# Scores from three 64-row products on the two row halves of the array, in a graph-attention layer on one core

## What was changed

Three half-height products per bank.

- Scores: each chunk is made of k_high q_high + k_high q_low + k_low q_high. Each product has 64 rows. The queries 0 to 511 (bank 0) work on rows 0 to 63 of the array and the queries 512 to 1023 (bank 1) on rows 64 to 127; a chunk has six matmuls instead of four.
- Projection: one plain fp32 matmul per half from x itself, each on 64 rows, instead of two fp32r matmuls per half from the split x. The rounding and splitting of x and of the weights go, on ScalarE, VectorE and GpSimd.
- q and k of one half lie on different row halves and are rounded and split together, by one 128 x 512 instruction per half on each of ScalarE and VectorE, instead of two of 64 x 512.
- The keys (four DMAs of 128 KB per batch) are copied to the other row half; the queries (two DMAs of 256 KB) no longer are. x is loaded once per batch instead of twice.
- At the start ScalarE rounds q and k of batch 0 ahead of the first group of adj and of x_nodes; before, it rounded them between and behind these.

```diff
-            def project(batch):
-                pe.wait_ge(x_split_done, batch + 1)
-                pe.wait_ge(k_split_done, after(batch * HALVES))
+            def project(batch, par):
+                pe.wait_ge(x_landed[par], (batch - par) * 8 + 16)
+                pe.wait_ge(qk_split, after(batch * HALVES))
                 for h in range(HALVES):
-                    cols = slice(h * BANK, (h + 1) * BANK)
-                    nc.tensor.matmul(misc[:, cols], w_high[:, :], x_split[:, cols],
-                                     start=True, stop=False)
-                    nc.tensor.matmul(misc[:, cols], w_low[:, :], x_split[:, cols],
-                                     start=False, stop=True).then_inc(projected, 1)
+                    last = nc.tensor.matmul(misc[:, h * BANK:(h + 1) * BANK], w_qk[rows(h), :],
+                                            x_half[rows(h), par, :], start=True, stop=True)
+                last.then_inc(projected, 1)
...
+            def keys(own, other, par, h, j):
+                at = slice(j % HALF_K * P, (j % HALF_K + 1) * P)
+                if j // HALF_K == h:
+                    return own[rows(h), par, at]
+                return other[rows(h), par, 1 - h, at]
...
                 if u == 0:
-                    pe.wait_ge(q_doubled[par], (batch - par) * 16 + 32)
-                    pe.wait_ge(k_split_done, after(batch * HALVES + HALVES))
+                    pe.wait_ge(k_doubled[par], (batch - par) * 32 + 64)
+                    pe.wait_ge(qk_split, after(batch * HALVES + HALVES))
+                products = [(k_high, qk_high, qk_high), (k_high, qk_high, qk_low), (k_low, qk_low, qk_high)]
                 for s in range(2):
                     j = 2 * u + s
                     pe.wait_ge(exp_done, exp_count(batch, j + 1 - SCORE_BUFS))
-                    for h in range(HALVES):
-                        cols = slice(h * BANK, (h + 1) * BANK)
-                        keys = k_split[:, par, j * P:(j + 1) * P]
-                        nc.tensor.matmul(scores[s][:, cols], keys, q_high[:, par, cols],
-                                         start=True, stop=False)
-                        last = nc.tensor.matmul(scores[s][:, cols], keys, q_low[:, par, cols],
-                                                start=False, stop=True)
+                    for n, (own, other, queries) in enumerate(products):
+                        for h in range(HALVES):
+                            last = nc.tensor.matmul(scores[s][:, h * BANK:(h + 1) * BANK],
+                                                    keys(own, other, par, h, j), queries[rows(h), par, h, :],
+                                                    start=(n == 0), stop=(n == len(products) - 1))
                     last.then_inc(scores_ready, 1)
...
             act.wait_ge(w_landed, 16)
-            nc.scalar.activation(w_high[:, :], w_raw, ACT.Copy).then_inc(w_rounded, 1)
-            round_x(0)
+            round_qk(0, 0, 0)
+            round_qk(0, 0, 1)
             round_adj(0)
-            round_xn(0)
-            round_xn(1)
-            round_xn(2)
-            round_q(0, 0)
-            round_xn(3)
+            for part in range(XN_PARTS):
+                round_xn(part)
             round_adj(1)
-            round_k(0, 0)
-            round_x(1)
...
-                    if projecting and u == 0:
-                        round_q(b + HEAD + 1, 1 - par)
-                    if projecting and u == 1:
-                        round_k(b + HEAD + 1, 1 - par)
-                    if splitting and u == 3:
-                        round_x(b + HEAD + 2)
+                    if projecting and u < HALVES:
+                        round_qk(b + HEAD + 1, 1 - par, u)
...
+            def split_qk(batch, par, h):
+                dve.wait_ge(qk_rounded, batch * HALVES + (h + 1))
+                nc.vector.scalar_tensor_tensor(
+                    out=qk_low[:, par, h, :], in0=misc[:, h * BANK:(h + 1) * BANK], scalar=bias[:, h:h + 1],
+                    in1=bits(qk_high[:, par, h, :]), op0=ALU.add, op1=ALU.subtract).then_inc(qk_split, 1)
```

More of the change, by code:

```diff
@@ L65, in sem @@
             return ctx.enter_context(nc.semaphore(name))
-        weights = sb("weights", [P, P + C + 1])
-        w_raw = weights[:, 0:P]
+        weights = sb("weights", [P, P + C + HALVES])
+        w_qk = weights[:, 0:P]
         wv = weights[:, P:P + C]
[L71 to L80, removed]
+        bias = weights[:, P + C:P + C + HALVES]
+        x_half = sb("x_half", [P, 2, BANK])
+        qk_high = sb("qk_high", [P, 2, HALVES, BANK], F32R)
+        qk_low = sb("qk_low", [P, 2, HALVES, BANK], F32R)
+        k_high = sb("k_high", [P, 2, BANK], F32R)
+        k_low = sb("k_low", [P, 2, BANK], F32R)
         x_nodes = sb("x_nodes", [P, NCH, B * C])
@@ L131, in gnn_resnorm_kernel @@
         w_landed = sem("w_landed")
-        x_landed = sem("x_landed")
+        x_landed = [sem(f"x_landed{i}") for i in range(2)]
         xn_landed = [sem(f"xn_landed{i}") for i in range(4)]
         adj_landed = [sem(f"adj_landed{i}") for i in range(RAW_ADJ)]
-        q_doubled = [sem(f"q_doubled{i}") for i in range(2)]
+        k_doubled = [sem(f"k_doubled{i}") for i in range(2)]
         out_stored = sem("out_stored")
@@ L142, in gnn_resnorm_kernel @@
         mixed = sem("mixed")
-        w_rounded = sem("w_rounded")
-        x_rounded = sem("x_rounded")
         xn_rounded = sem("xn_rounded")
         adj_rounded = sem("adj_rounded")
-        q_rounded = sem("q_rounded")
-        k_rounded = sem("k_rounded")
+        qk_rounded = sem("qk_rounded")
         exp_done = sem("exp_done")
         agg_copied = sem("agg_copied")
-        w_split = sem("w_split")
         zeros_set = sem("zeros_set")
@@ L157, in gnn_resnorm_kernel @@
         xn_split = sem("xn_split")
-        q_split = sem("q_split")
-        k_split_done = sem("k_split_done")
+        qk_split = sem("qk_split")
         max_done = sem("max_done")
@@ L169, in gnn_resnorm_kernel @@
         constant_set = sem("constant_set")
-        x_split_done = sem("x_split_done")
         adj_split = sem("adj_split")
@@ L177, in gnn_resnorm_kernel @@
         XN_K = NCH // XN_PARTS
-        FROM_ONE = (k_split_done, residual_added, agg_copied, scores_ready, mixed, centered,
+        FROM_ONE = (qk_split, residual_added, agg_copied, scores_ready, mixed, centered,
                     aggregated, normalized, out_stored)
@@ L193, in ax_count, with rows @@
             return group + (1 + Y_BANKS)
+        def rows(h):
+            return slice(h * C, (h + 1) * C)
         def half_k(h):
@@ L202, in _, with load_x @@
         def _(sp):
-            def load_x(batch):
-                for half in range(2):
-                    sp.dma_start(x_raw[half * C:(half + 1) * C, :], xT[batch]).then_inc(x_landed, 16)
+            def load_x(batch, par):
+                sp.dma_start(x_half[:, par, :], xT[batch]).then_inc(x_landed[par], 16)
             def load_adj(j):
@@ L212, in load_adj, with double_k @@
                 sp.dma_start(adj_raw[:, j % RAW_ADJ, :], adjT[j]).then_inc(adj_landed[j % RAW_ADJ], 16)
[L214 to L221, removed]
+            def double_k(batch, par):
+                sp.wait_ge(qk_rounded, batch * HALVES + HALVES)
+                for h in range(HALVES):
+                    sp.dma_start(bits(k_high[rows(h), par, :]),
+                                 bits(qk_high[rows(1 - h), par, h, :])).then_inc(k_doubled[par], 16)
+                sp.wait_ge(qk_split, after(batch * HALVES + HALVES))
+                for h in range(HALVES):
+                    sp.dma_start(bits(k_low[rows(h), par, :]),
+                                 bits(qk_low[rows(1 - h), par, h, :])).then_inc(k_doubled[par], 16)
+            load_x(0, 0)
             load_adj(0)
@@ L226, in _ @@
             load_adj(1)
-            sp.wait_ge(x_split_done, 1)
-            load_x(1)
+            load_x(1, 1)
             load_adj(2)
-            double_q(0, 0)
+            double_k(0, 0)
             load_adj(3)
-            sp.wait_ge(x_split_done, 2)
-            load_x(2)
-            double_q(1, 1)
+            sp.wait_ge(projected, 1)
+            load_x(2, 0)
+            double_k(1, 1)
             load_adj(4)
             load_adj(5)
-            sp.wait_ge(x_split_done, 3)
-            load_x(3)
+            sp.wait_ge(projected, 2)
+            load_x(3, 1)
             load_adj(6)
             load_adj(7)
-            double_q(2, 0)
+            double_k(2, 0)
             def store(b):
@@ L249, in _ @@
                     b = i * 2 + par
-                    sp.wait_ge(x_split_done, b + HEAD + 2)
-                    load_x(b + HEAD + 2)
-                    double_q(b + HEAD + 1, 1 - par)
+                    sp.wait_ge(projected, b + HEAD + 1)
+                    load_x(b + HEAD + 2, par)
+                    double_k(b + HEAD + 1, 1 - par)
                     store(b)
@@ L255, in _ @@
                 if b + HEAD + 1 < B:
```

(97 more changed lines are left out.)

## The computation

```python
Q = einsum('bnc,oc->bno', x, Wq) + bq
K = einsum('bnc,oc->bno', x, Wk) + bk
V = einsum('bnc,oc->bno', x, Wv)
score = einsum('bnc,bmc->bnm', Q, K)
score = softmax(score, axis=1)            # over the queries n
score = einsum('bnm,mc->bnc', score, adj)
out = einsum('bnm,bmc->bnc', score, V)
return layernorm(x + out)
```

## Baseline

| | before |
|---|---|
| time, median of 3 runs | 210.08 us (208.92 to 212.4) |
| the three times beside which the profile stands | 208.92, 210.08 and 212.4 us |
| profiled execution, own time (span, first to last instruction) | 208.4 us |
| TensorE matmul busy (PE) | 197.3 us, 95% |
| TensorE weight loads (PEld) | 121.6 us, 58% |
| VectorE busy (DVE) | 140.6 us, 67% |
| ScalarE busy (ACT) | 123.6 us, 59% |
| GpSimd busy (POOL) | 61.1 us, 29% |
| chain that ended last, by engine | PE 88%, DVE 4%, DMA 3% |
| granted TensorE clock, in 40 slices | 9 tenths or more in nearly all; 5 and 8 in slices 3 and 4 |

### One profiled run, no edit

How to read it: one execution, slowest core, us unless ns; L and a number is a source line. 1 busy time by engine, 2 the same in 40 slices (tenths; PEclk the granted TensorE clock), 3 DMA queues, 4 the chain that set the end, 5 groups by cost and what they waited for, 6 DMA issues and landing times.

```text
span 208.4 us, 2711 instructions
## 1 busy us (share of the span) xinstructions
PE 197.3 (95%) x870; PEld 121.6 (58%) x870; DVE 140.6 (67%) x295; ACT 123.6 (59%) x193; POOL 61.1 (29%) x46
## 2 busy tenths in 40 slices
PE   7579999999999999999999999999999999999990
PEld 3158888888888855465456546544654653563540
DVE  1479174575258768967968796797889686483175
ACT  3586265763388457694966769496767736651030
POOL 0004404404404021026304901740480035007063
PEclk9958999999999999999999999999999999999996
DMA  6999616209140032200450091046006001000102
GB/s 161 341 328 207 189 42 186 78 0 254 50 94 11 0 101 50 50 3 0 153 99 0 15 213 24 0 125 127 0 3 151 0 3 50 0 3 7 44 2 101
DMA packets 5738, 17.00 MB, mean 82 GB/s; under 512 B 864, under 2 KB 1248, under 8 KB 5728
## 3 DMA queue, kind: packets, MB, share of 16 engines
q1 hardware_dynamic: 5584, 16.78, 29.5%
q10 hardware_dynamic: 144, 0.10, 0.2%
HBM read 10.58 MB, written 2.10 MB: 61 GB/s over the span
## 4 chain that ended last, share of the span: by engine, by line
PE 88%; DVE 4%; DMA 3%; issue 1%; SPq 1%; ACT 1%; POOL 1%; POOLq 0%; DVEq 0%
PE acc L328 25%; PE scores L289 16%; PE scores L291 14%; PE acc L309 7%; PE acc L311 7%; PE acc L310 7%; PE misc L341 7%; PE scores L328 3%; DMA x_nodes<-xn 3%; PE misc L273 2%; PE misc L275 2%; DVE neg_max L549 1%; DVE xn_low L584 1%; DVE x_split L578 1%; DVE stats L657 1%
## 5 line engine op out<-in xcount | busy, mean ns | idle before, releaser
L456 ACT ACTIVATE probs<-scores,neg_max 128x1024 f32<-128x1024 f32 x64 | 71.0, 1113 | 40.0 <-DVE neg_max L549 40.0
L549 DVE TENSOR_REDUCE neg_max<-scores 128x1 f32<-128x1024 f32 x64 | 75.4, 1220 | 24.6 <-PE scores L291 24.6
L328 PE MATMUL acc<-probs,ax_scaled 128*64 128x512 f32 x224 | 53.6, 603 | 0.3 <-POOL ax_scaled L702 0.3
L289 PE MATMUL scores<-q_high,k_split 128*128 128x512 f32 x128 | 52.8, 413 | 0.0
L291 PE MATMUL scores<-q_low,k_split 128*128 128x512 f32 x128 | 50.3, 393 | 0.0
L289 PEld LDWEIGHTS scores<-q_high,k_split 128*128 128x128 f32 x128 | 24.0, 187 | 22.7 <-ACT probs L456 17.6
L727 POOL TENSOR_TENSOR adj_low<-adj_raw,adj_high 128x1024 fp32r<-128x1024 f32 x7 | 16.8, 2395 | 47.1 <-ACT adj_high L445 47.1
L328 PEld LDWEIGHTS acc<-probs,ax_scaled 128*64 128x64 f32 x224 | 13.9, 136 | 25.2 <-issue 24.8
L309 PE MATMUL acc<-xn_high,adj_high 128*128 128x512 f32 x64 | 26.1, 408 | 2.5 <-DVE xn_low L584 2.5
L291 PEld LDWEIGHTS scores<-q_low,k_split 128*128 128x128 f32 x128 | 24.1, 188 | 3.8
L310 PE MATMUL acc<-xn_low,adj_high 128*128 128x512 f32 x64 | 25.9, 404 | 0.0
(11 more groups left out here) (51 smaller groups left out, 167.7 us busy)
## 6 DMA issues: line engine op xcount, KB each, us to landing
x_raw<-xT SPq DMA_DIRECT2D x16, 256.0 KB, 4.1
adj_raw<-adjT SPq DMA_DIRECT2D x8, 512.0 KB, 4.5
x_nodes<-xn SPq DMA_DIRECT2D x4, 512.0 KB, 8.0
q_high<-q_high SPq DMA_DIRECT2D x8, 256.0 KB, 3.8
q_low<-q_low SPq DMA_DIRECT2D x8, 256.0 KB, 4.0
out<-normed SPq DMA_DIRECT2D x7, 256.0 KB, 2.0
out<-y SPq DMA_DIRECT2D x2, 128.0 KB, 1.7
weights<-w_all ACTq DMA_DIRECT2D x1, 96.5 KB, 2.9
```

The costliest lines, as they stand in the source:

```text
L289: nc.tensor.matmul(scores[s][:, cols], keys, q_high[:, par, cols], start=True, stop=False)
L328: last = nc.tensor.matmul(into[s * C:(s + 1) * C, h * BANK:(h + 1) * BANK], ax_scaled[:, par, 2 * u + s, :], probs[:, par, 2 * u + s, h * ...
L456: nc.scalar.activation(probs[:, par, j, :], scores[s][:, :], ACT.Exp, bias=neg_max[:, par, j:j + 1], accum_out=sums[:, par, j:j + 1]).then ...
L549: nc.vector.tensor_reduce(neg_max[:, par, j:j + 1], scores[s][:, :], AX_X, ALU.max, negate=True).then_inc(max_done, 1)
```

## Measured

The changed kernel took 213.5 us (median of 4, 212.69 to 214.92) against 209.53 us of the kernel before in the same comparison: a ratio of 1.02, 95% interval 1.0152 to 1.0249, so about 2% slower. The profiled execution took 212.69 us by its own time, with a span of 210.5 us; the span before was 208.4 us. In the later runs on one chip the kernel before had a median of 210.91 us; the sign of the difference is sure, its size less so.

What follows compares the result with a forecast made beforehand. The prediction took TensorE to bound the kernel and summed 210.1 - 6.5 (steady batches) - 3.7 (head) + 1.5 (start) to about 201.5 us, between 196 and 211; faster by over 2% with 0.73.

Steps and rivals of the forecast that it cites:

- +1.5 us for the start: Start: ScalarE rounds q and k before the adjacency, so the first product of adj and x moves back 1 to 2 us.
- -3.7 us for the head: Head: eight score steps between long TensorE groups each give the full 0.47 us, 3.7 us together.
- -6.5 us for the steady batches: Steady batches: six batches of four steps save about 6 us, with a little more in step 0, 6.5 us.
- beside the path: Roundings, splits and loads of x: having fewer of them was given no term in the sum.
- a loop: Steady step of 3.93 us: scores, two maxima, exponentials, scores again; one chunk's matmuls in it, so 0.24 us shorter.
- The assumption on which the whole range hung: Scores: both row halves work at the same time, so a chunk costs three slots, 0.70 us, instead of four, 0.94 us.
- the rival of 240 us: Scores: halves run one after the other, six slots a chunk, 64 chunks add 30 us; slower was given 0.16.
- eight aggregation records in 1.87 us: Aggregation: its eight records on two column halves take only 1.87 us together, given as support for halves working at once.

## Looking back

### Why the prediction of 201.5 us was wrong

The forecast added up +1.5 us for the start, -3.7 us for the head and -6.5 us for the steady batches. Measured by spans were +1.3 us up to the first scores, +4.9 us, -4.5 us, and +0.4 us at the end. The head alone makes 8.6 us of the 10.8 us between them.

**The main cause: an adjacency load stuck behind a copy.** The forecast had no term for SyncE's order. The change lets the copies of batch 1's keys wait until both halves of q and k are rounded and split, and the second half is made one step later than q was before. The load of adjacency group 4 stood behind these copies on SyncE's list, left at 40.12 us instead of 30.96 us, and one step of the head took 12.35 us instead of 7.25 us. With only that load and the next moved ahead of the copies, the changed kernel took 207.54 us, 1.5% faster than the kernel before, and the step 7.25 us; with only the wait put into the kernel before, the same step grew to 10.25 us. The forecast put the fewer roundings, splits and loads of x beside the path. It did not name the key copies, which take the place of the query copies, nor what stands behind them in the same queue: it put that term at nothing without a reason.

**The start cost about what was forecast, but could be mended.** The forecast gave 1.5 us for ScalarE's new order, by which q and k are rounded ahead of the adjacency. The first product of adj and x moved back by 2.3 us, 11.94 to 14.26 us, more than forecast; part of it is a table load of 1.28 us, which came behind the wait for the projection, where before it ran during the first transfers. By the first scores 1.3 us of the delay was left (25.50 to 26.80 us), because the slow clock at the start ends at about the same time in both kernels: adjacency products start 0.42 to 0.43 us apart until 17.20 us before and 17.38 us after. With x_nodes rounded first again (and the loads mended) the first product started at 10.55 us, 1.4 us earlier than in the kernel before, and the kernel took 203.67 us, 3.5% faster than before. One thing that fits the earlier start: x is loaded once instead of twice, the loads of x_nodes leave at 1.7 us instead of 2.6 us, and ScalarE could round their first part at 7.92 us instead of 9.48 us. No run changes these loads alone.

**The head's 3.7 us did not exist.** The forecast took 0.47 us off each of eight score steps, because the steps are bound by TensorE there. They are, but a step took 7.25 us before and after. The slots were saved: pairs on the two row halves start within 0.01 us of each other and follow at 0.23 us. The time goes at the borders: from 128-row to 64-row matmuls and back, the start-to-start distance is 0.32 to 0.33 us twice at each border instead of 0.23 us. That is four times 0.1 us. With three 128-row slots per chunk instead of three pairs, in a kernel that makes other scores, a step took 6.80 to 6.84 us. "TensorEngine Tiling (Array Packing)" of the Trainium skill, in "Key Properties", says that a change of tiling mode, other than a change of tile, drains TensorE; this trace agrees in that a border costs about 0.2 us. Before, scores and adjacency products were both 128 rows high and had no such border.

**The steady batches: a loop that did not bind yet.** The forecast read the 0.81 us in front of the scores' first weight load as a wait for exponentials: scores, maxima and exponentials form a loop that holds each step, and a shorter score chunk shortens it by 0.24 us. That gave 6.5 us for six batches. Measured are 4.5 us, 0.76 us for each full batch (18.48 to 17.72 us). The reading was wrong for the kernel before: the aggregation's matmuls fill that time, the scores follow its start at 1.86 us as the projection does, which needs no exponential, and the chain of a whole batch is TensorE alone. The change took time off TensorE, and the gain ended where the loop began to hold: in the second and fourth step of a batch TensorE now waits for an exponential before the second chunk, which starts 0.52 and 0.50 us behind the matmuls before it instead of 0.23 us. The four steps changed by +0.09, -0.13, -0.36 and -0.36 us, not by an even -0.24 us, so that the sum came as near as it did is partly luck. That the borders are not what holds a batch now is shown by the three 128-row slots: 17.92 us a batch. How much of the gain is due to the smaller roundings and splits on ScalarE and VectorE was not separated, and what a faster maximum or exponential would give was not tried.

**What was right.** The assumption on which the whole range hung, that the two row halves work at once, held; the rival of 240 us, the halves one after the other, did not occur. What the forecast named in its support does not show it, though: eight aggregation records in 1.87 us are also what eight matmuls one after the other at 0.24 us would take. With the two orders mended the kernel ran at 203.67 us, near the forecast, and that is luck. Of the 6.6 us of span saved against the kernel before, the start gave 2.3 us, where a loss of 1.5 us was forecast, the head 0.2 us instead of 3.7 us, and the steady batches 4.5 us instead of 6.5 us; the end lost 0.4 us.

### What to carry to other kernels

When a producer is moved or joined with another, follow its consumers' queues too: a copy that may itself be late by many microseconds must not stand ahead of a load that may not. Before counting saved slots, look at what shape stands before and behind them: a short burst of half-height matmuls between full-height ones paid two borders of about 0.2 us here. Before reading a weight load's idle time as a wait of TensorE, look at whether the matmuls ran on beneath it. And when an engine's first instruction changes, look at where its table load goes.

### What the runs showed that I had not expected

- A change between 128-row and 64-row matmuls cost about 0.2 us: the distance of starts is 0.32 us over the border and 0.33 us once more behind it, instead of 0.23 us. Two borders ate nearly all of the 0.47 us of two saved slots.
- An idle time of TensorE cost more than its length in one run and not in another: after 3.39 us of waiting and 0.9 us of matmuls at full speed, seven matmuls started 0.43 us apart, at a granted clock of 0.50 (1.2 GHz); after 2.69 us, in the kernel before with the loads held back, the granted clock stayed at 1.00.
